# Routed block of a two-layer AdaLN program: how token ranks are counted, where the affine is applied and which engine adds the residual

## What was changed

The affine of the norm is no longer applied to all of H before the scores: the router uses w_router times the scale row (`WROW`), and the gathered 128 rows are scaled and shifted (`selected`). H is later multiplied and shifted by rows that include the gate, both on VectorE (`gated_h`, `shifted_h`); GpSimd's two passes go. Score rows are made by matmuls with a broadcast score column as the stationary operand, and ScalarE copies them to SBUF. The comparisons leave their 0/1 results as bf16 without counting; TensorE sums them over the partitions with a matrix of ones, which gives the rank of each token along the free axis, so the one-hot comes out in the form that the scatter needs and is transposed for the gather. In the scatter, X and H are added by matmuls with the identity in the same PSUM accumulation, and ScalarE copies the sum to X (`x_out`). z becomes an early step. The places in all lists are set anew. The score constant is left out of the scores: it is the same for all tokens of a batch.

```diff
-                def gated_h(n, b):
-                    wait_apart(pool, s["gathered"], b + 1)
-                    wait_apart(pool, s["rows%d" % n], 8 * (b - n) + 16)
-                    nc.gpsimd.tensor_tensor(H[n][:], H[n][:], ROWS[n][:, 2, :].unsqueeze(1).to_broadcast([P, NT, D]),
-                                            ALU.mult).then_inc(s["gated_h"], 1)
-
-                def x_plus_h(n, b):
-                    wait_apart(pool, s["gated_h"], b + 1)
-                    xb = X[:, bass.ds(b * NT, NT), :]
-                    nc.gpsimd.tensor_tensor(xb, xb, H[n][:], ALU.add).then_inc(s["x_h"], 1)
-
-                staggered(pool, [(.7, gated_h), (.8, x_plus_h)], [])
...
                 def score_rows(n, b):
-                    pe.wait_ge(s["diagonals"], b + 1)
...
+                    pe.wait_ge(s["router"], 2 * b + 2)
+                    if not first(b, 2):
+                        wait_apart(pe, s["free"], b + 1)
+                    for i in range(NT):
+                        last = nc.tensor.matmul(BK[n][i // 4][:, (i % 4) * P:(i % 4 + 1) * P],
+                                                SCR[n][:, i:i + 1].to_broadcast([P, P]), ident[:], start=True, stop=True)
                     last.then_inc(s["score_rows"], 1)
 
-                def gather(n, b):
+                def ranks(n, b):
+                    for i in range(NT):
+                        pe.wait_ge(s["compared"], NT * b + i + 1)
+                        for c in range(2):
+                            nc.tensor.matmul(BK[n][2 + c][:, :], ONESB[:], compared(n, i)[:, c * 512:(c + 1) * 512],
+                                             start=(i == 0), stop=False)
+                    for i in range(NT):
+                        last = nc.tensor.matmul(BK[n][2 + i // 4][:, (i % 4) * P:(i % 4 + 1) * P], ONESB[:],
+                                                compared(n, i)[:, NT * P:], start=False, stop=(i % 4 == 3))
+                    last.then_inc(s["ranks"], 1)
+
+                def one_hot_t(n, b):
                     pe.wait_ge(s["one_hot"], b + 1)
                     for i in range(NT):
-                        nc.tensor.matmul(BK[n][2][:, 0:D], PM[n][:, i, :], H[n][:, i, :], start=(i == 0),
-                                         stop=(i == NT - 1))
+                        last = nc.tensor.transpose(BK[n][i // 4][:, (i % 4) * P:(i % 4 + 1) * P], PT[n][:, i, :], ident[:])
+                    last.then_inc(s["one_hotT"], 1)
+
+                def gather(n, b):
+                    pe.wait_ge(s["one_hotT_out"], b + 1)
                     for i in range(NT):
-                        last = nc.tensor.transpose(BK[n][i // 4][:, (i % 4) * P:(i % 4 + 1) * P], PM[n][:, i, :],
-                                                   ident[:])
+                        last = nc.tensor.matmul(BK[n][2][:, 0:D], PM[n][:, i, :], H[n][:, i, :], start=(i == 0),
+                                                stop=(i == NT - 1))
                     last.then_inc(s["gathered"], 1)
 
...
                 def qkv(n, b):
                     pe.wait_ge(s["u1T_out"], b + 1)
-                    pe.wait_ge(s["pt"], b + 1)
                     for m in range(2):
                         for gr in range(G4):
...
                 def scattered(n, b):
+                    pe.wait_ge(s["shifted_h"], b + 1)
                     pe.wait_ge(s["delta"], b + 1)
                     for i in range(NT):
                         o = BK[n][i // 2][:, (i % 2) * D:(i % 2 + 1) * D]
-                        last = nc.tensor.matmul(o, PT[n][:, i, :], U[n][:], start=True, stop=True)
...
+                        xt = X[:, bass.ds(b * NT + i, 1), :].rearrange("p a c -> p (a c)")
+                        nc.tensor.matmul(o, ident[:], xt, start=True, stop=False)
+                        nc.tensor.matmul(o, ident[:], H[n][:, i, :], start=False, stop=False)
+                        last = nc.tensor.matmul(o, PT[n][:, i, :], U[n][:], start=False, stop=True)
+                        if i % 2:
+                            last.then_inc(s["scattered"], 1)
+
+                staggered(pe, [(.1, score_rows), (.31, ranks), (.36, one_hot_t), (.44, gather), (.58, transpose2(U, "u1T", "u1", 3, 0)),
+                               (.6, qkv)],
+                          [(.02, scores), (.15, exp_transposed),
+                           (.2, heads), (.27, transpose2(U, "headsT", "heads_out", 1, 0)), (.32, attended),
+                           (.42, transpose2(U, "u2T", "u2", 1, D)), (.46, hidden), (.66, processed), (.72, scattered)])
 
...
                 def z(n, b):
-                    act.wait_ge(s["free"], b + 1)
+                    act.wait_ge(s["free"], b + 1 if first(b, 2) else 2)
                     act.wait_ge(s["mean"], b + 1)
+                    if not first(b, 2):
+                        act.wait_ge(s["scattered"], 4 * b - 4)
...
-                    last.then_inc(s["z"], 1)
...
+                        if i % 4 == 3:
+                            last.then_inc(s["z"], 1)
+
+                def x_out(n, b):
+                    for m in range(4):
+                        act.wait_ge(s["scattered"], 4 * b + m + 1)
+                        last = nc.scalar.activation(X[:, bass.ds(b * NT + 2 * m, 2), :],
+                                                    BK[n][m][:, :].rearrange("p (a b) -> p a b", a=2), ACT.Copy)
+                    last.then_inc(s["free"], 1)
+
+                def score_rows_out(n, b):
+                    act.wait_ge(s["score_rows"], b + 1)
+                    for c in range(2):
+                        last = nc.scalar.activation(SROW[n][:, c * 512:(c + 1) * 512], BK[n][c][:, :], ACT.Copy)
+                    last.then_inc(s["score_rows_out"], 1)
+
+                def one_hot_t_out(n, b):
+                    act.wait_ge(s["one_hotT"], b + 1)
+                    for c in range(2):
+                        last = nc.scalar.activation(PM[n][:, 4 * c:4 * c + 4, :],
+                                                    BK[n][c][:, :].rearrange("p (a b) -> p a b", a=4), ACT.Copy)
+                    last.then_inc(s["one_hotT_out"], 1)
+
+                def square1(n, b):
+                    act.wait_ge(s["selected"], b + 1)
+                    nc.scalar.activation(JUNK[n][:, 0, 0:D], SEL[n][:], ACT.Square,
                                          accum_out=SM[n][:, 0, 0:1]).then_inc(s["sum1"], 1)
-                    for c in range(2):
...
 
-                staggered(act, [(.06, z), (.66, selected), (.7, copy_ut("u1T", "u1T_out", 3, 0)), (.78, qk_out)],
-                          [(.12, exp), (.22, exp_t_out), (.4, copy_ut("headsT", "headsT_out", 1, 0, OT)), (.48, square2),
-                           (.56, copy_ut("u2T", "u2T_out", 1, D)), (.61, tanh)])
+                staggered(act, [(.11, score_rows_out), (.37, one_hot_t_out), (.53, square1),
+                                (.59, copy_ut("u1T", "u1T_out", 3, 0)), (.61, qk_out)],
+                          [(.03, exp), (.16, exp_t_out), (.28, copy_ut("headsT", "headsT_out", 1, 0, OT)), (.35, square2),
+                           (.43, copy_ut("u2T", "u2T_out", 1, D)), (.5, tanh), (.7, x_out)], [(.6, z)])
...
-                def h_part(k):
...
+                def router_row(n, b):
+                    dve.wait_ge(s["rows%d" % n], 8 * (b - n) + 16)
+                    nc.vector.tensor_tensor(AC[n][:], ROWS[n][:, 0:2, :], rows_of(n, 2, 2), ALU.mult)
+                    nc.vector.tensor_tensor(WROW[n][:], ROWS[n][:, 1, :], WR[:], ALU.mult).then_inc(s["wrow"], 1)
+
+                def router(k):
                     def step(n, b):
-                        link = Linker(dve, c_h, 4 * b + k, 2)
-                        tiles = H[n][:, 2 * k:2 * k + 2, :]
...
-                        link(nc.vector.tensor_tensor(tiles, tiles, rows_of(n, 1), ALU.mult))
-                        link(nc.vector.tensor_tensor(tiles, tiles, rows_of(n, 0), ALU.add))
-                        for i in range(2 * k, 2 * k + 2):
+                        dve.wait_ge(s["wrow"], b + 1)
+                        dve.wait_ge(s["z"], 2 * b + k + 1)
+                        if k == 0 and not first(b, 2):
+                            wait_apart(dve, s["one_hot"], b - 1)
+                        for i in range(4 * k, 4 * k + 4):
                             last = nc.vector.scalar_tensor_tensor(
                                 out=JUNK[n][:].rearrange("p a b -> p (a b)")[:, i * D:(i + 1) * D], in0=H[n][:, i, :],
-                                scalar=1.0, in1=WR[:], op0=ALU.mult, op1=ALU.mult, accum_out=SCR[n][:, i:i + 1])
+                                scalar=1.0, in1=WROW[n][:], op0=ALU.mult, op1=ALU.mult, accum_out=SCR[n][:, i:i + 1])
                         last.then_inc(s["router"], 1)
-                        link.done()
...
                     return step
 
...
+                def compare(i):
                     def step(n, b):
                         if i == 0:
...
```

(153 more changed lines are left out.)

## The computation

```python
h = _layernorm(x, axis=-1) * (1 + cb) + sb
x = x + gb * _L0_ffn_ref(h, ...)          # B = 8 batches, T = 1024, D = 256
...
def _L0_ffn_ref(x, w_router, W_qkv, W_out, g1, g2, W1, W2, W3):
    scores = x @ w_router
    _, idx = jax.lax.top_k(scores, CAP)                    # CAP = 128
    x_sel = jnp.take_along_axis(x, idx[:, :, None], axis=1)
    h = rmsnorm(x_sel, g1)
    ...                                                    # q, k, v; 16 heads of 16; causal softmax
    x_attn = o @ W_out.T
    h2 = rmsnorm(x_sel + x_attn, g2)
    x_ff = jax.nn.silu(h2 @ W1.T) * (h2 @ W2.T) @ W3.T
    return x.at[jnp.arange(Bq)[:, None], idx].set(x_sel + x_attn + x_ff)
```

## Where the time went without the edit

| | |
|---|---|
| median time | 2284.77 us |
| profiled execution | 2279.21 us, span 2277.5 us |
| busy: PE / VectorE / ScalarE / GpSimd | 73% / 63% / 60% / 15% of the span |
| GpSimd pass over H (L968), 128x2048 f32 | 8 times, 4506 ns each |
| transposes L1003, 48 | 143.4 us of PE idle ahead of them, 112.8 after VectorE's U |
| ScalarE copies L1111 to OT, 8 | 140.6 us of idle ahead of them, after L1003 |

### Profiler output for the unedited kernel

One profiled execution on the slowest core, in us unless ns is written; L12 is line 12 of the kernel. 1 busy time (PEld: TensorE's weight loads), 2 busy tenths in 40 slices (PEclk: granted clock), 3 DMA queues, 4 the chain that ended last, 5 costly groups with the idle time before them and its releaser, 6 DMA issues. The chain is left out here.

```text
span 2277.5 us, 29527 instructions
## 1 busy us (share of the span) xinstructions
PE 1672.5 (73%) x10214; PEld 967.2 (42%) x10222; DVE 1442.1 (63%) x3213; ACT 1373.4 (60%) x1226; POOL 345.2 (15%) x372
## 2 busy tenths in 40 slices
PE   4579796969888896977551677676667758899982
PEld 4323342424333342433131555455555634555552
DVE  2747475565847475562136667766776349999975
ACT  0099999999999999999931222022202137555630
POOL 0113132222313132221111011101110100000000
PEclk9769999999999899999875667666766778988986
DMA  3300000000000000000010000000000000100010
GB/s 122 102 1 1 1 1 2 1 2 1 1 2 1 2 1 2 1 1 1 1 58 14 1 8 8 0 7 7 7 0 7 1 19 1 37 18 18 18 37 20
DMA packets 30852, 30.49 MB, mean 13 GB/s; under 512 B 2628, under 2 KB 29936, under 8 KB 30704
## 3 DMA queue, kind: packets, MB, share of 16 engines
q1 hardware_dynamic: 30704, 28.57, 4.0%
HBM read 20.08 MB, written 8.49 MB: 13 GB/s over the span
## 5 line engine op out<-in xcount | busy, mean ns | idle before, releaser
L375 ACT ACTIVATE a_TP<-SC 128x2048 f32<-128x2048 f32 x288 | 565.2, 1962 | 116.8 <-PE SC L481 116.3
L381 ACT ACTIVATE a_TP<-a_TP 128x2048 f32<-128x2048 f32 x288 | 576.5, 2003 | 0.0
L503 PE MATMUL OB<-a_TP,a_VA 128*17 128x512 f32 (+3 forms) x3072 | 330.5, 528 | 3.1 <-POOL a_TP L350 3.1
L481 PE MATMUL SC<-a_QT,a_KT 64*128 64x512 f16 (+3 forms) x1536 | 187.4, 346 | 167.0 <-ACT a_TP L375 165.2
L350 POOL TENSOR_SCALAR_AFFINE_SELECT a_TP<-a_TP 128x512 f32<-128x512 f32 x256 | 190.4, 762 | 714.0 <-ACT a_TP L381 714.0
L481 PEld LDWEIGHTS SC<-a_QT,a_KT 64*128 64x128 f16 x1536 | 53.6, 97 | 396.9 <-ACT a_TP L375 367.7
L432 PE MATMUL AUX<-a_WQKV,a_HT 128*128 128x512 f32 x256 | 126.7, 622 | 4.9 <-DVE a_VR L669 3.8
L700 DVE COPY a_OS<-OB 128x512 f32<-128x512 f32 x64 | 44.0, 687 | 129.8 <-PE OB L503 128.9
L503 PEld LDWEIGHTS OB<-a_TP,a_VA 128*17 128x17 f32 x3072 | 62.7, 99 | 140.4 <-issue 113.6
L1003 PE MATMUL r_BK<-ident,r_U 128*128 128x128 f32 x48 | 16.0, 437 | 143.4 <-DVE r_U L1252 112.8
L968 POOL TENSOR_TENSOR r_H<-r_H,r_ROWS 128x2048 f32<-128x2048 f32 x8 | 36.0, 4506 | 502.9 <-PE r_BK L995 502.9
(11 more groups left out here) (306 smaller groups left out, 3416.2 us busy)
## 6 DMA issues: line engine op xcount, KB each, us to landing
X<-in_L_attn_x_dram SPq DMA_DIRECT2D x8, 1024.0 KB, 5.5
out_dram<-t_EKV SPq DMA_DIRECT2D x8, 1024.0 KB, 4.4
wmod<-in_L_wmod_dram SPq DMA_DIRECT2D x2, 1536.0 KB, 8.0
r_ROWS<-mod_dram SPq DMA_DIRECT2D x8, 384.0 KB, 6.6
r_N<-in_L_ffn_W_dram SPq DMA_DIRECT2D x2, 640.0 KB
r_NQ<-in_L_ffn_W_qkv_dram SPq DMA_DIRECT2D x1, 768.0 KB
r_N<-in_L_ffn_W_dram SPq DMA_DIRECT2D x1, 682.0 KB
a_Z<-in_L_attn_w_q_dram SPq DMA_DIRECT2D x1, 256.0 KB, 2.9
```

What stands on the lines that cost most here:

```text
L375: nc.scalar.activation(TP[:, u % NTP], SC[:], ACT.Tanh, scale=1.0 / (50.0 * DK ** 0.5 * SPLIT_SCALE ** 2)).then_inc(s_th, 1)
L381: nc.scalar.activation(t, t, ACT.Exp, scale=50.0).then_inc(s_ex, 1)
L481: last = nc.tensor.matmul(SC[:, j, at:at + n], KT[rows, pair, i * P:(i + 1) * P], QT[rows, pair, n0:n0 + n], start=True, stop=True)
L503: last = nc.tensor.matmul(OB[m % 2][32 * j:32 * j + DK + 1, to:to + n], VA[:, i, 4 * q + j, :], TP[:, u % NTP, j, at:at + n], start=(i == ...
```

## Timing with the edit

Change in run time: +4.3%.

The changed kernel takes 2383.02 us (median of 4; 2376.23 to 2384.24) against 2284.14 us: ratio 1.0432, 95% interval 1.0416 to 1.0449. It is 99 us slower, above the range of 2205 to 2312 us.

A forecast was written before the change was run, and what follows sets the result against it. The prediction took the chain of handovers along the batch, with VectorE's queue in the way, to bound the period. First batch 16 us and seven periods about 10 us saved: 2284.8 - 16 - 10 = 2258 us, range 2205 to 2312.

The forecast's parts named there:

- The step that failed: Routed block's period: most of VectorE's gain is given back by TensorE, saving 1 to 2 us per period, about 10 over seven.
- chain of handovers along the batch: Routed block: with VectorE's queue in the way, it bounds the 74.4 us period; no engine is full.
- VectorE's gain: Routed block, per batch: affine passes, diagonals, add to X and stalls go, two H passes come; about 16 us less work.
- TensorE's added columns: Routed block, per batch: 16 rank matmuls of 512 bf16 columns, and a scatter of 48 instructions instead of 16.
- The rival: Routed block: clock near 0.67, longer scatter and ranks whole on the chain, period 5 us longer; about 2304 us; 0.31 slower.
- The scatter: TensorE, on the chain: 16 to 48 instructions, 11.4 us more, less where the granted clock rises with denser work.
- The first batch: Routed block's start, with no partner to hide behind: its front shrinks from 58.5 to about 42 us.
- The score sums: First batch's front: half of the float32 score sums go, one reason given for its shrinking to about 42 us.

## Looking back

### Why the prediction was wrong

The change was forecast to save 26 us, 16 in the first batch and 10 over seven periods. It costs 99 us.

- **Main cause: the places of the steps.** The changed kernel's whole work takes 2235.13 us with the back chain placed first, against 2383.02 as changed and 2282 to 2285 for the kernel before. So the order of the steps costs 148 us here, more than the whole loss. Two places carry most of it. z of a batch waits for the scatter of the batch two before it, since both use one buffer H and the scatter now reads it, and z stood ahead of the query and key copies on ScalarE. These started 18.9 us after their input was ready, and the scores 5.9 us after the scatter, at a granted clock of 0.50. Moving z alone behind the copies out of the scatter gave 66 us (2317.17). The score rows stood ahead of the exponentials' transposes on TensorE, and held them for 6.6 us after the last exponentials were ready, first waiting for the router and then running. With the transposes and their copies alone moved ahead of the score rows and the comparisons, 47 us came back (2336.37). Both moves together gave 111 (2272.07).
- **The step that failed** is the one that charged the period with work only: "I take 1 to 2 us per period" saved. The forecast named the chain of handovers along the batch, with VectorE's queue in the way, as what bounds the period. Then it weighed VectorE's gain against TensorE's added columns, and never followed the new lists step by step for what each wait holds back. The period grew from 75.0 to 92.15 us, and what stood in the way were steps placed ahead of the back chain in the lists, of ScalarE and TensorE above all. The rival, 2304 us from a longer scatter at a low clock, was on the right side, and also charged work instead of order.
- **VectorE's gain was right in size and worth little there.** About 16 us less per batch was forecast; its busy time fell from 52.7 to 36.8 us a period. In a better order the same work ran 47 us below the kernel before. How much of these 47 us is VectorE's gain is not shown: the kernel before was never run with better places of its own. Two steps of 3.60 and 4.34 us beside GpSimd's passes take 0.16 us each without them.
- **The scatter was mis-sized, but right in kind.** 11.4 us more was taken for 32 more instructions; the scatter went from 5.8 to 10.6 us, 4.8 more, because the granted clock reads 1.00 in it, the higher of the two levels (2.4 GHz). In a scatter of the kernel before it averaged 0.62, at 0.36 us an instruction; the changed kernel scatters at 0.22. Putting the residual back on VectorE gave 55 us in the changed order (2328.21) and 41 in the good one (2194.47, the fastest of all). So this part of the change is a loss by itself in either order. It doesn't make the outcome: with it and a better order the kernel is faster than before.
- **The first batch was right in number, in part by luck:** about 42 us forecast for its front, 43.3 measured, 15 less than 58.5. Without affine passes and diagonals, and with z handed over in two halves, the score rows start 5.8 us after z instead of 14.1, and the comparisons take 8.4 us instead of 13.8, as forecast in kind. The score sums, forecast to be halved, are eight of 0.42 us in both kernels. Not counted for the front were two stalls beside GpSimd's passes: their end cuts the way from the gathered rows to u1's transposes from 10.8 to 4.0 us. About as much was lost again to steps that it also left out: the copies of the score rows (1.2), the rank sums and the one-hot's transposes ahead of the gather (3.3), and z ahead of the query and key copies (2.7).

The trace shows that a waiting step holds back those behind it: the transposes of the exponentials start at 1542.53, right behind the score rows, although the last exponentials had ended at 1535.9. This agrees with the Trainium skill, "PSUM — Partial Sum Buffer", section "Engine vs sequencer instructions": the queues of ScalarE and VectorE are strictly first in, first out, and matmuls start and complete in program order.

The gains of the single moves are measured on this kernel; how each stretch of the period would divide between the other moved steps (attended ahead of the ranks, hidden ahead of the gather, the gate ahead of the mean) was measured only as their sum: 2272.07 to 2235.13, 37 us. In it the scatter and the matmuls ahead of it (`processed`) also move ahead of query, key and value, and z goes back ahead of the query and key copies, where the scatter that it waits for is then over.

### What to carry to other kernels

In a software pipeline with a fixed list per engine, a step costs its own time and whatever the steps behind it lose while it waits. For every step that moves, write down what it waits for and what stands behind it; a step that prepares the next batch (here z and the score rows) belongs behind the steps of the chain that sets the period. Before throwing away a change that moves work off a busy engine and comes out slower, try its work in an order that serves the chain first.

### What the runs showed of the hardware

The comparisons run twice as fast per column once they read SBUF and count nothing: from 256 to 512 columns they grew from 346 to 479 ns (0.52 ns a column), where the counted ones from PSUM grew from 475 to 747 ns (1.06 ns). The Trainium skill, "VectorE: DVE Perf Modes", section "The perf-mode tier table", gives `tensor_scalar` a mode of twice the rate for float32 in SBUF, and under "Why PSUM operands drop a tier" only the single rate for float32 in PSUM. The measured slopes agree, though the runs don't part the memory from the counting.

The granted clock reads 1.00 in the changed kernel's scatter, whose 48 instructions follow one another without a gap, and 0.50 (the lower level, 1.2 GHz) in the scores that come after 5.9 us of idle time. In the kernel before the scores start after 1.7 us of idle time; their first two groups of eight run at 1.00, the next two at 0.50, with TensorE busy throughout. With z moved, where the scores followed the scatter at once, the four groups took 1.15, 1.15, 1.43 and 2.07 us in place of 2.07 each. So of the 92.15 us of a period the low clock cost the scores 2.5 us against that run.

A small VectorE step beside a GpSimd pass can last as long as the rest of the pass: in the kernel before a step of one column that starts 0.9 us into a pass of 4.50 us took 3.60 us, and ended with it; the same operation takes 0.16 us elsewhere.
